# Moving the first norm's sums into RWKV, and the end of the key search three iterations later

## What was changed

The edge search's remaining parts run in iterations 3 to 14 of the attention instead of 0 to 11, and the end-position transfers go into the SyncE queue behind the first table store instead of ahead of all stores. Inside RWKV, each iteration centres the eight tiles of the iteration before it into a small buffer `cen`, ScalarE squares them and VectorE sums them; after RWKV only centring and scaling are left, in eight pieces of 16 token columns, and TensorE waits for a piece instead of a half. The last burst of an iteration may hold six sort steps instead of five.

```diff
-FINAL=11
+LATER=3; FINAL=11+LATER
+        cen=front([8,D])
...
-            sp.wait_ge(s_eps,1)
-            with nc.allow_non_contiguous_dma(reason="node order"):
-                sp.dma_start(ep_d[1:M+1].rearrange("(t q) -> q t",q=P),endp[:,:]).then_inc(s_ep,16)
-                sp.wait_ge(s_ep,32)
-                sp.dma_start(startp[:,:],ep_d[0:M].rearrange("(t q) -> q t",q=P)).then_inc(s_epl,16)
+            def ends_out():
+
+                sp.wait_ge(s_eps,1)
+                with nc.allow_non_contiguous_dma(reason="node order"):
+                    sp.dma_start(ep_d[1:M+1].rearrange("(t q) -> q t",q=P),endp[:,:]).then_inc(s_ep,16)
+                    sp.wait_ge(s_ep,32)
+                    sp.dma_start(startp[:,:],ep_d[0:M].rearrange("(t q) -> q t",q=P)).then_inc(s_epl,16)
...
                     sp.dma_start(t4[:,8*j:8*j+8,:],nodeG[:,8*j:8*j+8,:]).then_inc(s_tst,16)
+                    if j==0: ends_out()
...
-                pe.wait_ge(s_xn,g//8+1)
+                pe.wait_ge(s_xn,g//2+1)
...
+            def norm_squared(k):
+
+                act.wait_ge(s_la,2*k+1)
+                A.activation(cen,cen,ACT.Square).then_inc(s_lb,1)
...
                 rate(i)
+                if i>=2: norm_squared(i-2)
...
+            def norm_centred(k):
+
+                t=slice(8*k,8*k+8); h=H[:,t,:]
+                for l in range(LANES): wait(l,k,"dve:h")
+                lk(V.tensor_reduce(lst[:,0,t],h,AX.X,ALU.add))
+                V.scalar_tensor_tensor(out=cen,in0=lst[:,0,t].unsqueeze(2).broadcast_to((P,8,D)),scalar=-1.0/D,in1=h,op0=ALU.mult,op1=ALU.add).then_inc(s_la,1)
+            def norm_variance(k):
+
+                dve.wait_ge(s_lb,k+1)
+                V.tensor_reduce(lst[:,1,8*k:8*k+8],cen,AX.X,ALU.add).then_inc(s_la,1)
...
                 if i: state(3,i-1)
+                if i>=2: norm_variance(i-2)
...
-                if i: output(i-1)
+                if i: output(i-1); norm_centred(i-1)
                 if i<ITERS:
-                    burst(i,67.0,5,13.0)
+                    burst(i,67.0,6,15.5)
...
+            norm_variance(ITERS-1)
             while at[0]<SORT: sort_step()
...
-            norm(0)
+            dve.wait_ge(s_lb,ITERS+1)
+            for c in range(8):
+                t=slice(16*c,16*c+16); r16=lambda r: lst[:,r,t].unsqueeze(2).broadcast_to((P,16,D))
+                lk(V.scalar_tensor_tensor(out=xn[:,t,:],in0=r16(0),scalar=-1.0/D,in1=H[:,t,:],op0=ALU.mult,op1=ALU.add))
+                V.tensor_tensor(xn[:,t,:],xn[:,t,:],r16(3),ALU.mult).then_inc(s_xn,1)
...
-            def prepare(i):
+            def prepare(n):
 
+                i=n-LATER
                 ki=K[0].bitcast(I32); kd=K[1].bitcast(I32)
                 if i==0: dve.wait_ge(s_l3,16*NT)
-                if i<4: below(NT//2+16*i,16,64,land3[:,16*i:16*i+16,:],land3[:,16*i:16*i+16,:],r3)
+                if 0<=i<4: below(NT//2+16*i,16,64,land3[:,16*i:16*i+16,:],land3[:,16*i:16*i+16,:],r3)
...
-                if i==FINAL:
+                if n==FINAL:
```

More of the change, by code:

```diff
@@ L819, in _ @@
             for i in range(1,ITERS): body(i,False)
+            norm_squared(ITERS-2)
             for c in range(3): state(c,ITERS-1)
             square(ITERS-1); squared(ITERS-1); deviation(ITERS-1); back(ITERS-1)
+            norm_squared(ITERS-1)
+            act.wait_ge(s_la,2*ITERS)
+            A.activation(lst[:,2,:],lst[:,1,:],ACT.Ln,scale=(1.0+EPS)/D,bias=eps[:,1:2]).then_inc(s_lc,1)
+            act.wait_ge(s_lc,1)
+            A.activation(lst[:,3,:],lst[:,2,:],ACT.Exp,scale=-0.5).then_inc(s_lb,1)
             for l in range(LANES): rwkv_ended(act,l,"dve")
             for l in range(LANES): act.wait_ge(L[l].ld,16*(ITERS+2))
[L824 to L836, removed]
             act.wait_ge(s_fw,16*10)
@@ L1068, in burst @@
                     if kind=="move": hold[0]=now+ROUND_US
+            V.memset(eps[:,1:2],EPS*EPS)
+            lk(V.memset(eps[:,0:1],EPS))
             dve.wait_ge(s_key,1)
@@ L1152, in _ @@
                 dve.wait_ge(L[l].ld,16*(ITERS+2)); rwkv_ended(dve,l,"pe","act","dve")
-            V.memset(eps[:,1:2],EPS*EPS)
-            lk(V.memset(eps[:,0:1],EPS))
             dve.wait_ge(s_mc,1)
             lk(V.tensor_copy(iot[:,:],iot_i[:,:]))
[L1158 to L1170, removed]
-            b4=lambda t: t.unsqueeze(1).broadcast_to((P,4)+tuple(t.shape[1:]))
-            norm(0)
+            b4=lambda t: t.unsqueeze(1).broadcast_to((P,4)+tuple(t.shape[1:]))
+            dve.wait_ge(s_lb,ITERS+1)
[3 more added lines that the diff above has]
+                V.tensor_tensor(xn[:,t,:],xn[:,t,:],r16(3),ALU.mult).then_inc(s_xn,1)
+            dve.wait_ge(s_xn,8)
             V.tensor_scalar(iom,iot[:,:],-8.0,None,ALU.add)
```

## What the kernel has to compute

```python
h = tok_ref(x, ...)                                   # 64 x 256 tokens, 64 channels
h = h + rwkv(layernorm(h), ...)                       # "RWKV"
h = h + moe_ffn0(layernorm(h), ...)                   # its gamma/beta norm follows a plain one:
                                                      # the "first norm" is both at once
h = h + window_attention(layernorm(h), ...)           # windows of 64, 8 heads
h = h + gat_moe_ffn1(layernorm(h), ..., edge_index)   # 262144 edges, softmax by destination

def layernorm(x, eps=1e-05):
    m = mean(x, -1); v = var(x, -1)
    return (x - m) / sqrt(v + eps)
# GAT: agg = segment_sum(h[src]*alpha, dst); e_max = segment_max(e, dst)
```

## Where the time went without the edit

| | us |
|---|---|
| median of three runs | 5363.1 |
| the profiled execution | 5375.05 |
| its span in the profile | 5373.3 |
| VectorE busy in the span | 2274.5 (42%) |
| TensorE busy (matmul) | 2490.7 (46%) |
| GpSimd busy | 2601.4 (48%) |
| last RWKV residual add starts | 1214.69 |
| eleven sort steps left after it end | 1241.34 |
| first norm, first pass starts | 1242.62 |
| first norm, last pass ends | 1277.61 |
| GpSimd's first gather after attention starts | 2427.72 |

### Its profile

The page is one execution under the profiler, slowest core; times in us unless marked ns, Lnnn a source line. Parts: engine busy times, 40 slices in busy tenths (PEclk is TensorE's granted clock), DMA queues, the critical chain, the costliest instruction groups (busy, mean ns, idle before and its releaser), DMA issues. The chain is left out here.

```text
span 5373.3 us, 70859 instructions
## 1 busy us (share of the span) xinstructions
PE 2490.7 (46%) x28363; PEld 1886.0 (35%) x28363; DVE 2274.5 (42%) x4952; ACT 1263.9 (24%) x2853; POOL 2601.4 (48%) x2593
## 2 busy tenths in 40 slices
PE   5889888985898689984231121211212112100000
PEld 5788888874223577872121010110101101000000
DVE  8867666679566567861111011110111101111037
ACT  2444444342454356651000000000000000000000
POOL 0000000000745102337777777777777777777764
PEclk8889999995999789985555555555555555555555
DMA  1033333330887130002111111111111111111124
GB/s 33 6 41 41 41 41 41 41 41 16 194 197 190 6 9 11 12 18 58 25 39 31 21 31 19 31 31 21 31 19 31 31 21 31 19 29 21 16 52 122
DMA packets 319288, 230.07 MB, mean 43 GB/s; under 512 B 177821, under 2 KB 268750, under 8 KB 316686
## 3 DMA queue, kind: packets, MB, share of 16 engines
q1 hardware_dynamic: 215374, 179.40, 16.2%
q0 software_dynamic: 82016, 33.49, 5.2%
q10 hardware_dynamic: 21632, 13.63, 1.0%
HBM read 153.62 MB, written 72.71 MB: 42 GB/s over the span
## 5 line engine op out<-in xcount | busy, mean ns | idle before, releaser
L411 PE MATMUL bank<-arena 64*64 64x64 f32 (+13 forms) x26246 | 2234.5, 286 | 2078.0 <-DVE arena L1368 1017.1
L411 PEld LDWEIGHTS bank<-arena 64*64 64x64 f32 (+5 forms) x26246 | 1652.9, 164 | 2663.4 <-DVE arena L1368 1040.7
L399 POOL DMA_INDIRECT arena<-node_table,arena x2048 | 2060.7, 1006 | 624.3 <-issue 624.3
L1379 DVE COPY arena<-arena 128x4 f32<-128x4 f32 x32 | 6.0, 188 | 2231.4 <-DMA arena<-node_table,arena 2231.4
L929 ACT ACTIVATE arena<-arena 128x512 f32<-128x512 f32 x32 | 20.1, 629 | 2459.5 <-DVE arena L1387 2459.5
L376 POOL MEMSET arena<- 128x256 f32 x1 | 0.3, 317 | 1207.8 <-DVE h_res L1100 1207.8
L391 POOL DMA_INDIRECT edge_dst_terms<-arena,start_idx x128 | 126.9, 991 | 523.7 <-DVE h_res L1353 376.3
L411 PE MATMUL bank<-ident,arena 128*128 128x128 f32 (+2 forms) x2048 | 261.9, 292 | 81.8 <-DVE arena L1350 44.7
L411 PEld LDWEIGHTS bank<-ident,arena 128*128 128x128 f32 (+2 forms) x2048 | 227.7, 169 | 99.6 <-DVE arena L1350 45.7
L1250 DVE TENSOR_TENSOR arena<-arena 128x512 f32<-128x512 f32 x256 | 171.1, 689 | 131.9 <-DMA arena<-gate_rows 82.2
L380 POOL DMA_INDIRECT arena<-row_pivots,pivot_row_idx x128 | 134.7, 1052 | 175.6 <-DVE pivot_row_idx L1209 126.1
(11 more groups left out here) (365 smaller groups left out, 2654.9 us busy)
## 6 DMA issues: line engine op xcount, KB each, us to landing
arena<-gate_rows SPq DMA_DIRECT2D x256, 256.0 KB, 8.6
arena<-node_table,arena POOLq DMA_INDIRECT x2048, 2.3
sums_sorted<-arena SPq DMA_DIRECT2D x32, 768.0 KB, 3.4
expert_out<-arena SPq DMA_DIRECT2D x64, 256.0 KB, 4.0
arena<-expert_out SPq DMA_DIRECT2D x16, 1024.0 KB, 5.7
sort_exchange<-arena SPq DMA_DIRECT2D x14, 1024.0 KB, 4.5
arena<-in_x_dram ACTq DMA_DIRECT2D x36, 256.0 KB, 4.4
edge_dst_terms<-arena SPq DMA_DIRECT2D x1, 4096.0 KB, 14.8
```

The source lines that it names most:

```text
L399: G.indirect_dma_start(out=rch[:,j%NB,c,:],out_offset=None,in_=tbl, in_offset=bass.IndirectOffsetOnAxis(ap=gidx[:,j*CW+c:j*CW+c+1],axis=0) ...
L411: mm=lambda o,a,b,st=True,sp_=True: nc.tensor.matmul(o,a,b,start=st,stop=sp_,skip_group_check=True)
```

## On the chip

New time over old: 1.0063, so slower.

The changed kernel takes 5397.06 us in the median (5388.03 to 5408.28, 8 runs), the kernel before 5362.65 us (5359.06 to 5368.11, 8 runs). The ratio is 1.0063, with a 95% interval of 1.0052 to 1.0074: 34 us slower. The forecast was 5361 us, 5335 to 5388.

A forecast was written before the change was run, and what follows sets the result against it. The prediction took one in-order chain to bound the kernel, with RWKV, the first norm and the early attention acting on the end. The terms +26 - 13 - 13 summed to 0; it forecast 5361 us, range 5335 to 5388.

The forecast's parts named there:

- RWKV at +26 us: In RWKV, sixth sort step and centring cost about 34 us over nine iterations, less some 8 us of waiting: +26.
- The norm at -13 us: In the first norm, four passes become sixteen, 35 to 20 us; the last iteration's sums cost 2 to 3: -13.
- The attention at -13 us: In early attention, the 35.4 us wait for gathered blocks goes; a new store wait of about 29 us counts +22: -13.
- a way to a slower end: RWKV's exchange not reached earlier in effect, and attention's new store wait paid whole at a lower TensorE clock: 5385 us.

## Review

### Why the prediction was wrong, point by point

**The main cause.** RWKV became 46.4 us longer, mostly since two things were put on VectorE between the residual add and Z1 (the addition that TensorE's next products wait for), where VectorE was already 4.4 us later than TensorE in iterations with a full burst of sort steps. One is the sixth sort step: put alone into the kernel before, it made it 24 us slower (ratio 1.0044). Undone in the changed kernel, it gave 24 of the 34 us back (ratio 1.0018 left). The other is the centring: with five steps, moving its two passes behind W, the addition after Z1, took the kernel from 10 us slower than before to 3 us faster, with the same work. The stretch from residual add to Z1 grew by 31.1 us over iterations 1 to 15 with both, by 16.0 with the step alone and 16.1 with the centring alone.

**The step that failed: RWKV at +26 us.** It was made of three claims.
- Nine iterations take the sixth step and pay 3.8 us each for it and the centring, 34 in all. The total is right, 31.1 us over iterations 1 to 15 and 2.8 in iteration 0, with some luck: the nine paid 30.6, and the centring cost the rest in iterations without a sixth step. Right also that the eleven sort steps left behind RWKV stay; they run from 1264.32 to 1290.61 in the changed kernel, 26.3 us as before. The sixth step only drew steps out of a slot in which VectorE waits anyway into one in which Z1 waits for VectorE.
- Less 8 us, since an exchange of the sort comes earlier and VectorE no longer waits for it. Wrong in sign, and the wait was another. At the end of iteration 4 VectorE had waited 6.98 us for TensorE, which itself stood 7.15 us with nothing named while an exchange was on its way. The wait for an exchange itself (11.58 us, in the head of iteration 4) had delayed next to nothing, for VectorE then waited 1.34 us more for ScalarE. With the new schedule TensorE's gap falls into that head, where VectorE has nothing else to do. The end of iteration 4 won 7.1 us, a shorter piece of the sort in iteration 3 another 2.5, and the head lost 12.6: 6.7 of gap and 6.0 because TensorE's granted clock was 0.50 for some 12 us behind the gap, where it had been 1.00. Net +3, an error of 11 us. The kernel before with the sixth step alone has the same gap, 6.68 us with a clock of 0.50 behind it.
- Squares and variance sums fall into waits. Not all: the stretch that holds them grew by 7.6 us, and by 2.5 with the centring behind W; 2.6 us of it is chance between two traces of the same code. Why the place of the centring matters for that stretch stays open.

The first claim cost nothing, the second 11 us, the third up to 8; with 2 us of small terms that is the 20 us by which RWKV was missed. Without them the time would have been some 5377 us by this sum, an estimate inside the range (5335 to 5388 us). Of the 36 us between forecast and result, RWKV explains 20, the norm 4 and the attention 2. Another 2 are the forecast's own, for its sum of 0 gives the 5363 us of before and not 5361. The rest is the part between the medians that the traces do not show.

**The norm at -13 us.** That was four long passes (35 us) made sixteen short ones (20 us), less 2 to 3 us for the last iteration's sums. It measured -8.9: 11.8 won, 2.9 spent on those sums. The sixteen shorter passes took 19.5 us as forecast. Missed was that TensorE needs the layer's weights before its first turn. They arrived so late that it started at 1310.53, 16 us after the first piece was scaled, and VectorE then waited 4.07 us for logits. Before, the longer norm had hidden that: TensorE's first turn came 32.1 us after the last sort step and waited for the norm alone; after the change it came 19.9 us after it.

**The attention at -13 us.** That was a wait of 35 us won and one of 29 us for a store lost, of which 22 were to count. Right in mechanism and near in size. The 35.4 us wait for gathered blocks went. In its place ScalarE waited 29.7 us for a store, for SyncE issued the end-position transfer at 1924.12 and then stood until 1958.76 for its end; the last 10.9 us are the store's own landing. In the traces the attention gained 37.3 and lost 26.2 us, net -11. Alone, this part made the kernel 6 us faster (ratio 0.9988). With the transfer issued by ScalarE, the whole change came level with the kernel before (ratio 0.9998): most of what the later search wins was given back to that wait. The Trainium skill says (DMA: Bandwidth & Descriptors, Issuing engines are not separate DMA queues) that transfers run on the same 16 DMA engines and interleave whichever engine issued them. The trace agrees: with the transfer issued by ScalarE, the store that SyncE issued beside it took 18.9 us to land instead of 2.2 to 3.1. It was needed only 5.6 us after that. So what the other queue took away was SyncE's standing at a semaphore; the DMA engines were as crowded as before.

**The other side.** The prediction named a way to a slower end, with 5385 us: an exchange that comes no earlier in effect, and the new wait paid in full at a lower clock. Half of it came. The exchange saved nothing, and the whole matter cost 3 us. The attention lost 26.2 us, not far from the 22 forecast. A lower clock took its part in RWKV; whether it did in the attention was not tried. The rest of the miss, squares and sums that found no wait and weights that came late, it did not name.

### What to carry to other kernels

In a chain of engines, a gap has to be measured at the very place where work is put. VectorE waited 7 to 15 us just behind W in six of fifteen iterations, and not at all ahead of Z1 where the burst was full. The same 1.4 us per iteration cost 12 us in total in one place and nothing that could be measured in the other. Work that a static schedule pulls forward pays only if it leaves the end, so count the steps left behind as well as those moved. A wait that goes may have been for something else than its neighbour suggests: read its releaser before counting it as won. When a slow transfer and its wait are moved in an in-order queue, look at who needs the next entry, and how soon.

### What the runs showed of the hardware

- Sending 16,384 words of 4 bytes in transposed order (64 KB) held its follower back by 33.5 us in the kernel before and 34.6 in the changed one (1867.66 to 1901.21 and 1924.12 to 1958.76), and by 35.8 to 38.1 us in five more traces. Most stores of 128 KB in the same stage landed in 2.2 to 3.1 us, so it is not the bytes. The same words in another order were not tried.
- A 128 KB store issued by another engine while that transfer was on its way took 18.9 us to land.
- TensorE stood about 5 to 8 us at a time with no releaser in the profile while an exchange of the sort was on its way, at one of the 14 exchanges in each of the eight traces (7.15 us before, 6.68 after; 4.71 to 8.45 in all). In the three kernels that send the end positions early it stood so once more, 6.20 to 7.10 us, during that transfer. What it waited for is not shown.
- Behind such a gap its granted clock was 0.50. In the head of iteration 4 this made its work 6.0 us longer than at 1.00. In the kernel before, where VectorE had sort steps to do behind the gap, the 0.50 (395.9 to 400 us) held nothing up that can be seen.
- The sixth step and the rest of the change added up: 24 us for the step alone, 10 for the rest with five steps, 34 together, each with an interval of some 6 to 9 us to either side.
